# Node stages of a two-layer graph network: indirect DMAs over 128 partitions, carries scattered into a node table

**Trace summary.** The page is one execution under the profiler, slowest core; times in us unless marked ns, Lnnn a source line. Parts: engine busy times, 40 slices in busy tenths (PEclk is TensorE's granted clock), DMA queues, the critical chain, the costliest instruction groups (busy, mean ns, idle before and its releaser), DMA issues. The chain is left out here.

```text
span 3825.6 us, 86839 instructions
## 1 busy us (share of the span) xinstructions
PE 3353.5 (88%) x26344; PEld 3202.5 (84%) x26344; DVE 2837.1 (74%) x4882; ACT 1251.4 (33%) x3131; POOL 2267.5 (59%) x2029
## 2 busy tenths in 40 slices
PE   2199999999999036999999999999999999999933
PEld 1088888888888026999999999999999999999933
DVE  4266666666666126999999999999999999999923
ACT  1033333333332012333433333343333334333310
POOL 4577777777776626555555555555555555555451
PEclk7599999999999557999999999999999999999965
DMA  7599999999999113444444444444444444444420
GB/s 241 168 273 279 281 277 281 278 280 280 277 281 253 23 40 93 129 126 125 125 128 129 128 128 125 125 126 128 129 129 128 124 125 127 128 129 129 126 63 17
DMA packets 850866, 619.62 MB, mean 162 GB/s; under 512 B 498034, under 2 KB 740035, under 8 KB 850655
## 3 DMA queue, kind: packets, MB, share of 16 engines
q1 hardware_dynamic: 680068, 501.07, 43.8%
q0 software_dynamic: 63840, 89.72, 11.7%
q10 hardware_dynamic: 106902, 28.19, 3.5%
HBM read 335.76 MB, written 283.61 MB: 162 GB/s over the span
## 5 line engine op out<-in xcount | busy, mean ns | idle before, releaser
L1270 POOL DMA_INDIRECT xg<-h_tab,src_i x808 | 959.2, 1187 | 221.3 <-issue 188.3
L777 POOL DMA_INDIRECT kv<-kv_tab,src_i x808 | 800.9, 991 | 246.1 <-issue 246.1
L1365 ACT ACTIVATE z_hi<-bank 128x512 fp32r<-128x512 f32 (+1 forms) x1010 | 558.8, 595 | 1087.3 <-PE bank L1296 1087.2
L1280 POOL TENSOR_TENSOR kq<-kvs,q_of 128x512 f32<-128x512 f32 x202 | 259.8, 1286 | 767.0 <-DVE kvs L1442 767.0
L1321 PE MATMUL bank<-C_hi,z_hi 128*128 128x256 f32 x4040 | 674.3, 296 | 0.0
L1432 DVE TENSOR_TENSOR z_lo<-bank,z_hi 128x512 fp32r<-128x512 f32 x808 | 520.5, 686 | 178.9 <-ACT z_hi L1365 165.6
L1321 PE MATMUL bank<-C_lo,z_hi 128*128 128x256 f32 x4040 | 604.6, 279 | 0.0
L1296 PE MATMUL bank<-ident,z 128*128 128x128 f32 x4040 | 542.6, 273 | 67.8 <-DVE z L1417 67.8
L1417 DVE TENSOR_TENSOR z<-xg,sh 128x1152 f32<-128x1152 f32 x404 | 550.7, 1363 | 9.0 <-DMA xg<-h_tab,src_i 9.0
L1321 PEld LDWEIGHTS bank<-C_lo,z_hi 128*128 128x128 f32 x4040 | 530.9, 188 | 0.0
L1321 PEld LDWEIGHTS bank<-C_hi,z_hi 128*128 128x128 f32 x4040 | 529.5, 189 | 0.4
(11 more groups left out here) (232 smaller groups left out, 4457.3 us busy)
## 6 DMA issues: line engine op xcount, KB each, us to landing
w_tab<-wsb SPq DMA_DIRECT2D x202, 512.0 KB, 3.6
win<-w_tab SPq DMA_DIRECT2D x202, 512.0 KB, 4.7
sum_edge<-rowt SPq DMA_DIRECT2D x202, 288.0 KB, 2.6
q_edge<-zq SPq DMA_DIRECT2D x202, 256.0 KB
qs<-q_edge SPq DMA_DIRECT2D x202, 256.0 KB, 2.9
sum_edge<-rows ACTq DMA_DIRECT2D x202, 136.0 KB
qs<-q_edge SPq DMA_DIRECT2D x202, 128.0 KB
drow<-dst_tab SPq DMA_DIRECT2D x202, 128.0 KB
```

The costliest lines, as they stand in the source:

```text
L777: pool.indirect_dma_start(kv[b][:, q, :], None, kv0_tab, bass.IndirectOffsetOnAxis(ap=src_i[:, i * Q + q:i * Q + q + 1], axis=0))\
L1270: pool.indirect_dma_start(xg[b][:, q, :], None, h1_tab, bass.IndirectOffsetOnAxis(ap=src_i[:, i * Q + q:i * Q + q + 1], axis=0))\
L1280: pool.tensor_tensor(kq[:, :].rearrange("p (q o) -> p q o", q=Q), kvs[b][:, :, 0:O1], q_of[b % 2][:, :].rearrange("p (q o) -> p q o", q=Q) ...
L1365: nc.scalar.activation(z_hi[b % 2][f, k, :], bank[ZB[k]][f, :], ACT.Copy).then_inc(hi_out, 1)
```

**Starting point.**

- median of 3 runs: 3825.73 us (3824.03 to 3826.35)
- profiled execution: 3827.33 us
- its span, first to last instruction: 3825.6 us
- mean granted TensorE clock: 0.932
- PE busy: 3353.5 us (88%)
- DVE, ACT, POOL busy: 2837.1 (74%), 1251.4 (33%), 2267.5 us (59%)

**Task.**

```python
h = relu(layernorm(x))
# layer 0: attention, 4 heads of 16
q, k, v = h @ Wq + bq, h @ Wk + bk, h @ Wv + bv
score = exp(clip(sum(k[src] * q[dst], per head) / 8, -5, 5))
wv = segment_sum(v[src] * score, dst);  z = segment_sum(score, dst)
o = (wv / (z + 1)) @ Wo + bo
t = h @ Wf + bf + o
x = x + t + (layernorm(t) * gamma + beta)
h = relu(layernorm(x))
# layer 1: tensor product with dynamic weights, 8 heads of 16
q = h @ Wq1
wk, wv = mlp(edge_attr_64), mlp'(edge_attr_64)
k = wk * sum_s edge_attr_9[:, s] * (h[src] @ Cqk[:, s])        # v alike, with Cv
attn = sum(q[dst] * k, per head)
alpha = exp(attn - segment_max(attn, dst)[dst]);  alpha = alpha / (segment_sum(alpha, dst)[dst] + 1e-16)
out = h @ Wself + segment_sum(v * alpha, dst) @ Wout
x = x + batchnorm over the nodes(out)
```

**Change tried.**

1. The operands of the indirect DMAs (`tiles_i`, `tile_rows`, `start_i`, `last_i`, `qn`, `q1n`, `own`) get 128 partitions in place of 125, and the DMAs go over all of them. POOL fills what DVE and ACT don't write: `tiles_i` and `last_i` with 0, `start_i` with an index beyond the bound, `qn` and `q1n` with 0.
2. The carries go to the nodes instead of being fetched: `carry0_tab` and `carry1_tab` have a row for each node. `into_i` says for each tile which node its carry belongs to, or an index beyond the bound where the tile's first edge begins a node or the node goes on into the next tile. Seven scatters put `crows` there (`put_carry`), between gathers 18 and 19 of own (20 and 21 in the last stage), and SP loads `car` with one plain DMA. `tile_i` is gone, and in the middle stage the multiplication by `over`.
3. For that the tables are zeroed: `carry0_tab` by four DMAs ahead of the first edge loop's loads on SP, `carry1_tab` by nine DMAs in the middle stage from a new tile `zeros`. For `into_i`, 14 DMAs of SP load each tile's neighbours' destinations (`before_r`, `after_r`), and DVE compares.
4. `zrow` shrinks from 101 to 26 rows and is set first; ACT issues fills 0 to 3 at once, instead of SP behind `near`.

```diff
-            zrow = tsb("zrow", [P, 101, D])
+            zrow = tsb("zrow", [P, 26, D])
...
-                    sp.wait_ge(pad_set, 3)
+                    sp.wait_ge(pad_set, 4)
...
-                    for k in range(4):
-                        sp.dma_start(*fills[k]).then_inc(filled[k], 16)
...
                 def _(act):
+                    act.wait_ge(pad_set, 1)
+                    for k in range(4):
+                        act.dma_start(*fills[k]).then_inc(filled[k], 16)
                     act.wait_ge(w2z, 3)
...
                 def _(pool):
+                    pool.memset(zrow[:, :, :], 0.0).then_inc(pad_set, 1)
+                    pool.wait_ge(pad_set, 1)
                     pool.memset(padi[:, 0:EP - E], PAD).then_inc(pad_set, 1)
                     pool.memset(padi[:, EP - E:], PAD + 1).then_inc(pad_set, 1)
-                    pool.memset(zrow[:, :, :], 0.0).then_inc(pad_set, 1)
+                    pool.wait_ge(pad_set, 3)
+                    pool.memset(before_r[:, :, :], -1).then_inc(pad_set, 1)
...
+                    pool.memset(tiles_i[:, :], 0).then_inc(poolc, 1)
+                    pool.memset(start_i[:, :], 4 * E).then_inc(poolc, 1)
+                    pool.memset(last_i[:, :], 0).then_inc(poolc, 1)
+                    pool.memset(qn[:, :, :], 0.0).then_inc(poolc, 1)
...
                             for a, b in loads:
                                 sp.dma_start(a, b).then_inc(W_SEM, 16)
+                            for g in range(7):
+                                n = P if g < 6 else NT - 6 * P
+                                lo = 1 if g == 0 else 0
+                                sp.dma_start(before_r[lo:n, g, :], dst_tab[g * P + lo - 1:g * P + n - 1, P - 1:P],
+                                             allow_slow_non_contiguous=True).then_inc(sides_in, 16)
+                                sp.dma_start(after_r[0:n, g, :], dst_tab[g * P + 1:g * P + n + 1, 0:1],
+                                             allow_slow_non_contiguous=True).then_inc(sides_in, 16)
...
+                    for a in range(0, NJ, 7):
+                        b = min(a + 7, NJ)
+                        sp.dma_start(carry0_tab[0:N, :].rearrange("(p j) d -> p j d", j=NJ)[:, a:b, :],
+                                     zq[0:NP, 0:(b - a) * F0].rearrange("p (j d) -> p j d", d=F0)).then_inc(q1_filled, 16)
                     pipelined(sp, [(load_ef, 4), (load_q, 4), (store_w, -1), (fill_q1, 0)], RING)
...
+        def get_own(pool, own, sum_edge, got, j0, j1):
+            for j in range(j0, j1):
+                pool.indirect_dma_start(own[:, j, :], None, sum_edge,
+                                        bass.IndirectOffsetOnAxis(ap=last_i[:, j:j + 1], axis=0)).then_inc(got, 16)
+
+        def put_carry(pool, crows, carry_tab, ready, put):
+            for g, (a, b) in enumerate(c_groups):
+                pool.wait_ge(ready, g + 1)
+                pool.indirect_dma_start(carry_tab, bass.IndirectOffsetOnAxis(ap=into_i[0:b - a, g:g + 1], axis=0),
+                                        crows[0:b - a, g, :], None, bounds_check=N, oob_is_err=False).then_inc(put, 16)
...
-                    pool.wait_ge(c_put, 16 * 7)
-                    for j in range(NJ):
-                        pool.indirect_dma_start(
-                            car[:, j, :], None, carry0_tab,
-                            bass.IndirectOffsetOnAxis(ap=tile_i[:, j:j + 1], axis=0)).then_inc(car_got, 16)
+                    pool.wait_ge(onesw, 1)
+                    pool.memset(zeros[:, :], 0.0).then_inc(zeros_set, 1)
+                    pool.wait_ge(zeros_set, 1)
+                    pool.memset(q1n[:, :, :], 0.0).then_inc(q1_zero, 1)
+                    get_own(pool, own, sum0_edge, own_got, 0, 18)
+                    put_carry(pool, crows, carry0_tab, c_out, c_put)
+                    get_own(pool, own, sum0_edge, own_got, 18, NJ)
...
+                    sp.wait_ge(zeros_set, 1)
+                    for a in range(0, NJ, 3):
+                        b = min(a + 3, NJ)
+                        sp.dma_start(carry1_tab[0:N, :].rearrange("(p j) d -> p j d", j=NJ)[:, a:b, :],
+                                     zeros[:, 0:(b - a) * F2].rearrange("p (j d) -> p j d", d=F2)).then_inc(carry_zero, 16)
+                    sp.wait_ge(c_put, 16 * 7)
+                    sp.dma_start(car[:, :, :], carry0_tab[0:N, :].rearrange("(p j) d -> p j d", j=NJ)).then_inc(car_got, 16)
...
-                    step(dve.tensor_tensor(car[:, :, :], car[:, :, :], bcast(over[:, :], 2, F0), ALU.mult))
```

More of the change, by code:

```diff
@@ L137, in gnn @@
         sum0_edge = dram("sum0_edge", (NTR * P, F0))
-        carry0_tab = dram("carry0_tab", (NTR, F0))
+        carry0_tab = dram("carry0_tab", (N + 1, F0))
         h1_tab = dram("h1_tab", (N, D))
@@ L239, in gnn @@
             kvq = tsb("kvq", [NP, NJ, 3 * D])
-            qn = tsb("qn", [NP, NJ, D])
+            qn = tsb("qn", [P, NJ, D])
+            before_r = tsb("before_r", [P, 7, 1], I32)
+            after_r = tsb("after_r", [P, 7, 1], I32)
+            into = tsb("into", [P, 3, 7])
             x_in, lin, rows_in, pad_set, zero_set = sem("x_in"), sem("lin"), sem("rows_in"), sem("pad_set"), sem("zero_set")
@@ L257, in gnn @@
             fill_parts = [(0, 26), (26, 51), (51, 76), (76, 101)]
-            fills = [(q0_fill[a][:, lo:hi, :], zrow[:, lo:hi, :]) for a in range(NTR // 101) for lo, hi in fill_parts]
+            fills = [(q0_fill[a][:, lo:hi, :], zrow[:, 0:hi - lo, :]) for a in range(NTR // 101) for lo, hi in fill_parts]
             n_groups = [(a, min(a + 5, NJ + 1)) for a in range(0, NJ + 1, 5)]
@@ L1017, in gnn @@
             crows = sb("crows", [P, 7, F0], F32, ph)
-            own = sb("own", [NP, NJ, F0], F32, ph)
+            own = sb("own", [P, NJ, F0], F32, ph)
+            zeros = sb("zeros", [NP, 3 * F2], F32, ph)
             car = sb("car", [NP, NJ, F0], F32, ph)
@@ L1505, in gnn @@
             crows = sb("crows7", [P, 7, F2], F32, ph)
-            own = sb("own7", [NP, NJ, F2], F32, ph)
+            own = sb("own7", [P, NJ, F2], F32, ph)
             car = sb("car7", [NP, NJ, F2], F32, ph)
@@ L1530, in _ @@
                     pool.memset(onesn[:, :], 1.0).then_inc(ones7, 1)
-                    for j in range(NJ):
-                        pool.indirect_dma_start(
-                            own[:, j, :], None, sum1_edge,
-                            bass.IndirectOffsetOnAxis(ap=last_i[:, j:j + 1], axis=0)).then_inc(own_got, 16)
-                    pool.wait_ge(c_put, 16 * 7)
-                    for j in range(NJ):
-                        pool.indirect_dma_start(
-                            car[:, j, :], None, carry1_tab,
-                            bass.IndirectOffsetOnAxis(ap=tile_i[:, j:j + 1], axis=0)).then_inc(car_got, 16)
+                    pool.wait_ge(ones7, 1)
+                    get_own(pool, own, sum1_edge, own_got, 0, 20)
+                    put_carry(pool, crows, carry1_tab, c_out, c_put)
+                    get_own(pool, own, sum1_edge, own_got, 20, NJ)
                 @block.sync
@@ L1544, in _ @@
                     load_last_rows(sp, lrows, sum1_edge, last_got)
-                    for g, (a, b) in enumerate(c_groups):
-                        sp.wait_ge(c_out, g + 1)
-                        sp.dma_start(carry1_tab[a:b, :], crows[0:b - a, g, :]).then_inc(c_put, 16)
                     sp.wait_ge(c_put, 16 * 7)
+                    sp.dma_start(car[:, :, :], carry1_tab[0:N, :].rearrange("(p j) d -> p j d", j=NJ)).then_inc(car_got, 16)
                     sp.wait_ge(x_ready, 1)
@@ L1656, in _ @@
                     step(dve.tensor_tensor(ratio[:, 0, :, :], ratio[:, 0, :, :], bcast(has[:, :], 2, H1), ALU.mult))
-                    step(dve.tensor_tensor(own[:, :, O1:O1 + H1], own[:, :, O1:O1 + H1], ratio[:, 0, :, :], ALU.mult))
+                    step(dve.tensor_tensor(own[0:NP, :, O1:O1 + H1], own[0:NP, :, O1:O1 + H1], ratio[:, 0, :, :], ALU.mult))
                     step(dve.tensor_tensor(car[:, :, O1:O1 + H1], car[:, :, O1:O1 + H1], ratio[:, 1, :, :], ALU.mult))
-                    step(dve.scalar_tensor_tensor(top[:, :, :], own[:, :, O1:O1 + H1], 1e-16, car[:, :, O1:O1 + H1],
+                    step(dve.scalar_tensor_tensor(top[:, :, :], own[0:NP, :, O1:O1 + H1], 1e-16, car[:, :, O1:O1 + H1],
                                                   ALU.add, ALU.add))
@@ L1664, in _ @@
                         step(dve.tensor_tensor(ratio[:, k, :, :], ratio[:, k, :, :], top[:, :, :], ALU.mult))
-                    for k, t in enumerate((own, car)):
+                    for k, t in enumerate((own[0:NP, :, :], car)):
                         step(dve.tensor_tensor(t[:, :, 0:O1].rearrange("p j (h d) -> p j h d", d=DH),
@@ L1668, in _ @@
                                                bcast(ratio[:, k, :, :], 3, DH), ALU.mult))
-                    step(dve.tensor_tensor(own[:, :, 0:O1], own[:, :, 0:O1], car[:, :, 0:O1], ALU.add))
```

(1 more changed line is left out.)

78 lines of the change are left out of this document (41 added, 37 removed).

**Forecast.** Node stages were bound by GpSimd's rows of indirect DMAs, the first by SP's program order. Middle -41.1, last -27.4, first +6.3, first loop's start +5.0 gave -57.2: 3769 us, range 3748 to 3792.

**Outcome.** The edit saved 1.0% of the run time.

The changed kernel takes 3787.1 us, median of four runs (3781.2 to 3787.9), against 3825.9 before: a ratio of 0.9896, 95% interval 0.9879 to 0.9913. The forecast was 3769 in a range of 3748 to 3792. So the direction and the range held, and the forecast was 18 us too low: 38.8 us were saved, not 57.2.

A forecast was written before the change was run, and what follows sets the result against it.

The forecast's parts named there:

- leaves alone: Both edge loops between the node stages: code untouched by the change; the second loop's forecast difference was 0.
- rival (a): Indirect scatters: over 128 partitions they stay at 1.19 us, costing 17.2 us, time 3786; chance 0.15.
- 128 partitions: Indirect DMAs in the node stages: pitch 0.268 us less each, gathers to 1.245, scatters to 1.227.
- Middle stage: Node stage between the edge loops: 34.4 us saved up to the projections plus 6.7 from q1n scatters, together 41.1.
- the 34.4 of the chain: Middle stage: DVE's first node operation 32.5 us earlier, and one of its three 1.93 us operations gone.
- rival (c): TensorE's clock in the last and middle stages: stays up or never rises, 3750, or 3774 the other way; chance 0.08.
- Last stage: Node stage at the end: car load comes last, taking 15.3 us; 27.4 us saved, bounds 13.7 and 36.
- First stage: Start of the kernel: early fills +6, side loads +7.0, scatters -6.7, sum +6.3 us.
- the +6 taken: First block: early fills delay xs and the pads behind it, next block 6 us late, between -4.3 and +8.
- The 14 side loads: First stage: before_r and after_r issues on SP ahead of 24 fills, 7.0 us, bounds 5.6 and 8.4.
- the shorter tile_rows gathers: First stage: these gathers get shorter inside SP's time, so counted at nothing.
- Start of the first loop: First edge loop: four zero DMAs for carry0_tab ahead of ef and qs cost 5 us, bounds 0.8 and 6.

The follow-up runs named there:

- after_old_addresses: Changed kernel with into_i declared 128x25 instead of 128x7, so tiles behind it lie where they lay in the kernel before: 3774.3 us, ratio 0.9865.
- before_moved_addresses: Kernel before with an unused 928-byte tile ahead of has, moving later tiles to the changed kernel's addresses modulo 1024: 3836.6 us, ratio 1.0028.
- after_shift_xg: Changed kernel with xg alone moved to 32 modulo 128 in the second edge loop by unused tiles around it: 3773.5 us, ratio 0.9862.
- after_shift_z_hi: Changed kernel with an unused 32-byte tile ahead of z_hi in the second edge loop, moving z_hi and the tiles behind it: 3786.7 us.
- after_zero_carry_late: Changed kernel with the four DMAs zeroing carry0_tab issued in late steps of the first edge loop instead of ahead of it: 3777.3 us, ratio 0.9873.
- after_fills_on_sp: Changed kernel with the first four zero fills issued from SyncE behind the near loads, not first from ScalarE: 3780.0 us, ratio 0.9877.
- before_128: Kernel before with only its indirect DMAs widened to 128 partitions; carries, fills and addresses as before: 3786.1 us, ratio 0.9897.

**Why the prediction was off, point by point.**

**The step that failed** is one of a single clause, that the change "leaves alone" the two edge loops. The second loop took 11.2 us more. That this comes from the addresses behind into_i is shown in both directions (after_old_addresses, before_moved_addresses), that xg's alone gives it back in one (after_shift_xg). The prediction weighed every instruction of the diff and not the sizes of the tiles in it: into_i is 72 bytes shorter than tile_i, by the allocator's steps 96. Of the 18 us between forecast and result this is 11; without it the changed kernel took 3774.3, 5 us from the forecast.

That the range held is in part luck. Its upper end was made for rival (a), which did not happen, and 11 of the 18 us by which the forecast was missed, those of the second loop, were in no rival. In the first stage two terms missed in opposite directions.

**128 partitions** held. An undisturbed gather is at 0.94, a scatter at 0.974 to 0.975 where 0.925 was taken; 25 scatters cost 1.2 us more than the sum had. Rival (a), scatters at 1.19, gave 3786, almost the measured time, and is wrong all the same: a time alone does not choose between rivals.

**Middle stage**, -36.7 for -41.1. DVE's first node operation came 49.1 us after the stage's start (some 50 forecast), 31.9 us earlier than before where 32.5 were worked out, and was released by own; car, forecast to meet it, was there when its turn came one operation later. The first q1 scatter came only 31.3 us earlier, the 34.4 of the chain less 3.1, and most of that is the clock that TensorE was granted. The last products of the stage, in the changed kernel's timeline, and the clock beside them (the number after the busy times):
```profile
1370.82 8.66 PE L1166 MATMUL bank<-Wq1s,hT 64*125 64x128 f32 x50 [0.58 <-ACT hT L1189]
```
```profile
1374.00:1380.00 6.00, 5.48 (x26) 5.17 (x25) 0.00 (x0) 2.52 (x5) 0.00 (x0) 0.50 0.00 0
```
Before, the same 50 took 5.95 us, the clock at 1.00 (2.4 GHz) from 1396 to 1400; now it fell to 0.50 (1.2 GHz) while TensorE was at work, 2.7 us more. That is rival (c), in the other direction and in one stage. It is not shown to come from the change: in before_moved_addresses, the kernel before at other addresses, the same 50 took 8.75 us, and in after_old_addresses, after_shift_xg, after_shift_z_hi and after_zero_carry_late 6.0, with the stage at 170.1 to 172.1.

**Last stage**, -25.7 for -27.4. The car load was last, as forecast, and released DVE 57.5 us after the stage's start (55 forecast) and 16.8 us after its own issue, for 15.3. Alone it moved at 130 to 141 GB/s, as taken (131). But in the ten us from 3697 it moved only 1.2 of its 1.8 MB, so 0.6 MB took the 6.8 us before, beside own's last gathers; the sum had no term for that.

**First stage**, +3.5 for +6.3. The first block cost 6.0, the +6 taken, and after_fills_on_sp shows 5.3 of it to be the fills. The 14 side loads cost 8.1 us of issue for 7.0 (one took 1.97), and the 25 scatters gave 5.5 for 6.7. Given back were 3.1 us in the q_tab store. The prediction put the shorter tile_rows gathers, which run beside that store, at nothing; before_128 shows 2.9 of the 3.1 with fills, carries and SyncE's order as before, so it goes with the 128 partitions. Which of the transfers does it is not tried. Some 2 us in small pieces make up the rest. SP's wait for the pads was 16.0, forecast some 15.

**Start of the first loop**, +7.9 for +5. The mechanism held, the size did not: not only the 6.5 us of zeros, but the issues of ef and qs behind them took 1.0 to 1.9 us each instead of 0.4 and 0.5, so the first transpose came 11.95 us after the block's start where 8 were forecast, 8.8 later than before. The bound of 6 was too tight.

Summed over the profiled executions: 11.2 + 4.4 + 2.9 + 1.7 - 2.8 = 17.4 of the 18.

**What to carry to other kernels.**

A node count of 125 partitions cost twice here: an indirect DMA on it takes 1.21 us of GpSimd where 128 take 0.94, and a plain DMA moves at a third of the rate (131 GB/s against 429). Padding the one and cutting the other into 112 and 13 is a few lines each. The padding alone gave as much as the whole change; the restructuring paid, by another 35 us, only when its side costs were mended. Before a change is judged, cut both traces at the same block starts: the restructuring was worth 29.5 us in its own two stages and lost as much or more elsewhere, 11 of them because a small tile ahead of a hot one changed its size. And a transfer begun early on a second queue is not free: here it made small transfers on the path wait.

**What was not expected of the hardware.**

- Addresses of on-chip tiles moved a loop of 2211 us, with TensorE never idle, by -2 to +26 us; that of one tile, xg, alone by 13 (2222.4 to 2209.2). With xg at 32 or 96 modulo 128 the loop took 2209 to 2212, at 0 modulo 128 2221 to 2224, at 64 (with all other tiles) 2237. GpSimd's gathers went the other way, 1171 to 1304 ns in the loops of 2209 to 2212 us and 954 to 959 in the longer ones.
- Fourteen zero fills of 128 partitions held SyncE's queue for 25.9 us instead of 32.2 once the 125-partition stores ahead of them were cut; no run shows why.
- The q_tab store, 125 partitions with 25 pieces of 256 bytes each, held SyncE's queue for 19 to 23 us; cut in two, with kv_tab's, for 16.7 together.
